# A four-stage graph network: PNA chain steps without a one-hot tile wait for the preceding step

### What is the reference?

```python
def _pna_layer(h, src, dst, WM, bM, WU, bU, g_t, b_t, Wmix, bmix, g_o, b_o):
    n = h.shape[0]
    msg = jnp.concatenate([h[src], h[dst]], axis=1) @ WM + bM
    deg = jax.ops.segment_sum(jnp.ones(src.shape[0], h.dtype), dst, num_segments=n)
    denom = jnp.maximum(deg, 1.0)[:, None]
    s = jax.ops.segment_sum(msg, dst, num_segments=n)
    mean = s / denom
    mean_sq = jax.ops.segment_sum(msg * msg, dst, num_segments=n) / denom
    var = jax.nn.relu(mean_sq - mean * mean)
    std = jnp.sqrt(var + 1e-30)
    has = (deg > 0)[:, None]
    mx = jnp.where(has, jax.ops.segment_max(msg, dst, num_segments=n), 0.0)
    mn = jnp.where(has, jax.ops.segment_min(msg, dst, num_segments=n), 0.0)
    agg = jnp.concatenate([mean, mx, mn, std, var, s], axis=1)
    ...
```

### What does the change do?

After a step's second operation VectorE now waits until both operations are through, if the pair has no one-hot tiles or all 25 of them have been issued before this step. That is 8 steps in each of a layer's first 27 pairs (the last eight of the second block) and all 28 in the last pair. Steps with a one-hot tile beside them are as before, and so is what is computed.

```diff
@@ -1392,6 +1392,8 @@
                                 st.wait(st.n - 1)
                             st.add(V.scalar_tensor_tensor(rv[:, h, j, 2 * F:], before[:, 2 * F:],
                                                           cont_now[:, h * n + j:h * n + j + 1], mv[:, h, j, F:], ALU.mult, ALU.add))
+                            if not one_hots or s == T:
+                                st.wait()
                             for _ in range((2 if j < 5 and not h else 1) if one_hots and s < T else 0):
                                 one_hot(ring, near, b + 1, s)
                                 s += 1
```

### Where does the old version spend its time?

One profiled execution on the slowest core, in us unless ns is written; L12 is line 12 of the kernel. 1 busy time (PEld: TensorE's weight loads), 2 busy tenths in 40 slices (PEclk: granted clock), 3 DMA queues, 4 the chain that ended last, 5 costly groups with the idle time before them and its releaser, 6 DMA issues.

```text
span 8767.2 us, 182483 instructions
## 1 busy us (share of the span) xinstructions
PE 2965.1 (34%) x68209; PEld 2632.5 (30%) x68209; DVE 5494.6 (63%) x19895; ACT 1078.5 (12%) x2576; POOL 6109.1 (70%) x5711
## 2 busy tenths in 40 slices
PE   4766455545555455554555551000010000000000
PEld 3766444444444345444454440000000000000000
DVE  6777676666776667675776766666646666533332
ACT  0100122222222222222122220000000000000000
POOL 3777577774777747776577745777757777467776
PEclk9888677777777777777777775555555555555555
DMA  2222244441444324443244422222222222121111
GB/s 93 78 77 77 61 149 147 152 147 63 150 147 153 137 72 152 149 147 119 94 148 144 151 98 75 63 67 67 67 73 62 65 67 67 53 62 51 51 50 47
DMA packets 299213, 853.22 MB, mean 97 GB/s; under 512 B 121431, under 2 KB 122408, under 8 KB 269528
## 3 DMA queue, kind: packets, MB, share of 16 engines
q1 hardware_dynamic: 93976, 593.04, 17.5%
q0 software_dynamic: 184096, 199.72, 11.5%
q10 hardware_dynamic: 21024, 59.38, 2.1%
HBM read 289.31 MB, written 562.03 MB: 97 GB/s over the span
## 4 chain that ended last, share of the span: by engine, by line
POOL 62%; issue 22%; DVE 6%; DMA 5%; PE 3%; ACT 1%; DVEq 0%; SPq 0%; POOLq 0%; ACTq 0%
POOL gath L485 32%; POOL qsel L485 16%; POOL XT L485 13%; DMA qsel<-pna_table,srci 2%; PE psO L761 1%; POOL nodes L485 1%; DVE msgs L1251 1%; DVE Z L960 1%; DMA rgat_table<-tab 1%; DMA gath<-rgcn_table,reli 1%; DVE fa L1012 1%; PE psT L754 1%; PE psO L641 0%; DMA runs<-rows 0%; DVE msgs L960 0%
## 5 line engine op out<-in xcount | busy, mean ns | idle before, releaser
L485 POOL DMA_INDIRECT qsel<-pna_table,srci x1232 | 1534.7, 1246 | 724.5 <-issue 372.1
L485 POOL DMA_INDIRECT gath<-rgat_table,reli x1568 | 1584.1, 1010 | 499.1 <-issue 499.1
L1389 DVE SCALAR_TENSOR_TENSOR rows<-rows,negs_now,msgs 128x128 f32<-128x128 f32 x3136 | 1085.2, 346 | 1055.8 <-ACT msgs L880 979.2
L485 POOL DMA_INDIRECT XT<-pna_table,srci x1232 | 1323.4, 1074 | 375.5 <-issue 366.9
L676 PE MATMUL psH<-Z,qx 128*128 128x64 bf16 (+1 forms) x23100 | 1482.1, 203 | 73.3 <-DVE qx L1042 15.1
L676 PEld LDWEIGHTS psH<-Z,qx 128*128 128x128 bf16 x23100 | 1340.6, 104 | 188.4 <-DVE qx L1042 185.3
L676 PE MATMUL psH<-QN,qx 128*128 128x64 bf16 x10080 | 1135.4, 203 | 0.0
L1393 DVE SCALAR_TENSOR_TENSOR rows<-rows,cont_now,msgs 128x128 f32<-128x128 f32 x3136 | 1085.6, 346 | 0.0
L676 PE MATMUL psH<-Z,tab 128*128 128x64 bf16 (+1 forms) x15400 | 977.9, 199 | 95.7 <-DVE tab L1042 60.0
L485 POOL DMA_INDIRECT gath<-rgcn_table,reli x784 | 760.8, 970 | 320.2 <-issue 243.7
L676 PEld LDWEIGHTS psH<-QN,qx 128*128 128x128 bf16 x10080 | 982.5, 105 | 0.0
(11 more groups left out here) (319 smaller groups left out, 7329.0 us busy)
## 6 DMA issues: line engine op xcount, KB each, us to landing
runs<-rows SPq DMA_DIRECT2D x224, 1792.0 KB
runs<-rows SPq DMA_DIRECT2D x56, 1008.0 KB
gath<-in_pna_near ACTq DMA_DIRECT2D x116, 384.0 KB
runs<-rows SPq DMA_DIRECT2D x28, 924.0 KB
qx<-rgat_spread SPq DMA_DIRECT2D x56, 448.0 KB, 5.5
gath<-rgat_table,reli POOLq DMA_INDIRECT x1568
runs<-rows SPq DMA_DIRECT2D x56, 448.0 KB
qsel<-pna_table,srci POOLq DMA_INDIRECT x1232
```

Of the source, the lines that this page charges most:

```text
L485: pool.indirect_dma_start(dst, None, table, bass.IndirectOffsetOnAxis(ap=idx, axis=0), **({} if bound is None else dict(bounds_check=bound ...
L1389: st.add(V.scalar_tensor_tensor(rv[:, h, j, 0:2 * F], before[:, 0:2 * F], negs_now[:, h * n + j:h * n + j + 1], mv[:, h, j, 0:2 * F], ALU. ...
```

### How long did it take before?

| | |
|---|---|
| time, median of 3 runs (range) | 8690.01 us (8685.97 to 8723.33) |
| time of the profiled execution | 8768.97 us |
| its span | 8767.2 us |
| POOL busy | 6109.1 us (70%) |
| DVE busy | 5494.6 us (63%) |
| PE busy | 2965.1 us (34%) |
| ACT busy | 1078.5 us (12%) |
| the chain that ended last | POOL 62%, issue 22%, DVE 6%, DMA 5%, PE 3%, ACT 1% |

### What was predicted before the run?

GpSimd's row gathers were taken to set the pace; 2.4 us x 108 pairs = 260 us, plus about 5 us in each last pair, less 2 us, gave about 270 us saved: 8420 us, range 8320 to 8520 us.

### Did it help?

New time over old: 0.9716, so faster.

The kernel takes 8453.63 us (median of four runs, 8440.6 to 8459.34) against 8693.81 us before (four runs, 8685.97 to 8723.33): a ratio of 0.9716, with a 95% interval of 0.969 to 0.9741. The profiled execution after took 8453.01 us, so that it is like the timed ones; that of before took 8768.97 us, 75 us more than the median of its kernel. The difference between the two traces (315.9 us of span) is therefore larger than the measured gain of 240 us.

What follows compares the result with a forecast made beforehand.

Steps and rivals of the forecast that it cites:

- GpSimd as the path: In the passes where the change acts, GpSimd's row gathers set the pace, 22 issued per pair of blocks.
- A step was to go from 0.53 to 0.65 us: VectorE's steps without a one-hot tile: 0.26 + 0.35 + 0.035 us once drained, so eight take 1 us more.
- VectorE's idle time to absorb it: VectorE has some 9 us of idle time per pair to absorb the 1 us that eight drained steps add.
- The small delays beside the one-hot tiles: The rest of the gathers' 4.7 us per pair above unhindered, beyond the 3 us stall; it stays.
- A run of these operations was to hold GpSimd until it ends: Eight unbroken VectorE steps without a one-hot tile hold up one gather per pair, 4.59 us in the example.
- 3 us of stall per pair: Estimated GpSimd delay per pair from a gather held through the unbroken steps without a one-hot tile.
- 0.6 us were to stay: Part of the 3 us per pair left for three or four gathers each delayed a little by a step.
- 5 us in each layer's last pair: Saving of about 5 us in each last pair, where 28 steps are drained.
- the terms made 280 us: Savings of 2.4 us x 108 pairs = 260 us, plus about 5 us in each last pair.
- sum of 270 us: Total forecast gain: 260 us, plus about 5 us in each last pair, less 2 us for its lengthened tail.
- The opposite outcome allowed for: Gaps too short for a gather; 976 steps of 0.12 us more add 117 us; slower by over 0.5%: 0.04.

Runs made afterwards that it cites:

- the first experiments: Four changes to the kernel before (median 8759 us there): lump delay 0.9963, drain every fourth step 0.9755, one-element constant 0.9719, one-element product 0.9695.

### Why was the prediction right, and where it was off?

The prediction was 8420 us in a range of 8320 to 8520 us, faster with a chance of 0.92; measured were 8453.63 us.

**The main cause, as measured.** GpSimd's row gathers set the pace of the PNA passes. Before, VectorE ran 16 operations of the segment chain (scalar_tensor_tensor: scalar times or plus tensor, then max or plus tensor; 128 elements) with no break in nearly every pair of blocks, and one gather in each such run finished only after the last of them: one took 4.59 us, where an unhindered one takes 0.94 us. The wait after each step breaks that run. In the two traces the gathers over 1.5 us went from 152 to 14, and the time they were above unhindered from 338 to 12 us; the span fell by 316 us. With at least the same added VectorE time in one lump behind the run, the ratio to before was 0.9963 (0.9899 to 1.0026), and 112 runs still held one gather each, as before; so it is the break and not the slower chain that gains. And with the run lengthened, by a third independent operation of the same kind and width in each step, the gathers grew to 6.0 us and the kernel became slower, 8970 us (ratio 1.0312).

**The forecast had GpSimd as the path, with a gather's stall costing the kernel its full length.** Right. The busy time of the PNA gathers fell by 321 us and the span by 316 us, with GpSimd's idle time before them unchanged (724.5 and 375.5 us before, 724.4 and 375.4 us after).

**A step was to go from 0.53 to 0.65 us, and VectorE's idle time to absorb it.** Right: steps start at 2284.03 and 2284.68 us after the change. VectorE's idle time before the chain fell from 1056 to 663 us and did not run out.

**The small delays beside the one-hot tiles were to stay.** Right: gathers up to 1.5 us were together 190 us above unhindered before, 195 us after.

**A run of these operations was to hold GpSimd until it ends.** Right for the gather that is caught: in each of the 112 runs in which gathers began, exactly one ended 0.81 to 0.82 us after the run's last operation. It is not so for every gather: 65 of the 177 that began in such a run got through in 0.94 to 1.02 us.

**3 us of stall per pair were forecast, of which 0.6 us were to stay, and 5 us in each layer's last pair.** In the steps that the change drains, the stall was 2.7 us per pair (and 4.6 us in the last pairs), and 0.1 us stayed: gathers that start in the drained steps are mostly unhindered (295 of 460 took under 0.98 us). The two errors partly cancel, which is luck: these steps saved 299 us from trace to trace (the gathers begun in them were 309 us above unhindered before, 10 us after), where the terms made 280 us. The rest of the 321 us came from gathers outside these steps, which the forecast left at nothing.

**Where it was off: the profiled execution taken for the kernel.** The forecast took its sum of 270 us off the median, but read the stalls from a profiled execution that took 75 us more than that median. From trace to trace the gain is 316 us, more than the 270 us forecast; from median to median it is 240 us, less. How long the stalls of the timed runs were is in no trace. It fits the mechanism that they vary, since which gather of a run is caught, and so how long it waits, depends on hundredths of a microsecond: of 55 gathers that began 0.51 to 0.52 us into a run before, 31 got through unhindered and 24 took some 4.59 us; where one got through, a later one was caught and waited less. The kernel before spread over 130 us in thirteen executions beside the first experiments (8660 to 8790 us), but only over 24 to 37 us in the three other sets; the kernel after over 19 us in its four (8441 to 8459 us). That the spread, or the difference between 316 and 240 us, is stalls was not shown.

**The opposite outcome allowed for was gaps too short for a gather, and 8807 us.** It did not happen: a gap of some 0.04 us is enough. Not even a gap is needed. One constant written per partition between the steps, with VectorE never drained, gave a ratio of 0.9719, and a 128-element product of two tensors 0.9736; in the latter's trace two gathers in a row ended 0.82 us after the end of a product. So "an unbroken run holds GpSimd" was right, but the break need not be idle time, as the prediction had it.

**What the Trainium skill says of it.** The Trainium skill, "SBUF — State Buffer", section "Who interferes with whom", describes a port pair that VectorE and GpSimd share as an exclusive lock, and says that a VectorE instruction with two SBUF inputs contends with a GpSimd instruction that reads SBUF. Of VectorE's two-port modes it says that whoever comes second is blocked for the whole instruction. The traces agree that the gather waits and does not merely slow down: it ends 0.81 to 0.82 us after the run. But a wait of one instruction is too short: the gather of 6.00 us outlasted 19 of them. And two inputs alone do not tell the cases apart: the wide product of two tensors also delays a gather, but only to its own end (1.12 to 1.15 us). Why one kind of operation hands on to its like without letting a waiting gather in, and a product of tensors does not, stays open.

### What carries over to other kernels?

If GpSimd issues the transfers that set the pace, look in its timeline for single issues several times as long as the rest and see what VectorE runs beside them: the mean of the group (1,246 ns) hides one stall of 4.59 us among gathers of 0.94 us. A run of 128-element scalar_tensor_tensor operations is then better broken, by a wait or by a small operation or one of another kind between, as long as VectorE has idle time; the wait cost 0.12 us a step and gained 2.8%. The profiled execution should be set beside the timed ones before its microseconds are subtracted: here it was 75 us longer than the median, and the gain between the traces was 316 us where the timed gain was 240 us.

### What did the runs show of the hardware that was not expected?

- A gather held off by VectorE ends 0.81 to 0.82 us after the operation that frees it (112 of 112 held gathers in the kernel before, 387 of 390 with the wide product between), however long it waited: from 0.2 us with the product to 8.5 us at most where the run was lengthened by a third operation of its kind.
- Back-to-back scalar_tensor_tensor operations of 128 elements start every 0.26 us, and 16 or 24 of them hold one gather off to the end, though others that began in the run's first 1.8 us got through (65 of 177 in the kernel before); a one-element operation of the same kind between them (ratio 0.9731) or a 128-element product of two tensors (0.9736) does not extend the run but ends it.
- The wide product starts its successor after 0.21 us, the chain's operation after 0.26 us, both on 128 elements from two inputs.
